# Cross-attention and a routed expert layer: the experts' 32 tiles in one pass, or 26 and 20 tiles in two

## The edit

The experts run in two phases. Groups 0 to 5 form the first, with 26 tiles of 256 rows, groups 6 and 7 the second, with 20 tiles of 128 rows; each phase has its own list and its own table. The tile loop is put into the same loop over slots, from slot 139 on (its first transpose at slot 137), so the norms, routing and listing of groups 6 and 7 and the second table lie between first-phase tiles. The steps before it (norms, logits, listing) move up by some four slots per group. The first phase's results are loaded back, added and stored from slot 167 on, among the tiles of the second phase; a fourth load-back buffer is there, SyncE stores in ScalarE's place, and all the adds are VectorE's. The rounded high parts of k and q are written by ScalarE in place of VectorE. The two hidden halves of a tile share one PSUM bank and one semaphore step.

```diff
-    LAST_SLOT = ALL + 3 * UNITS + 0
+    USUAL = {"x stats": -26, "x scalars": -24, "xn": -22, "cT": -16, "k": -15, "k low": -14, "xT": -13, "q": -12,
+             "q low": -11, "v": -7, "add bias": 12, "sums 0": 22, "sums 1": 24, "norm 0": 23, "norm 1": 25, "O": 26,
+             "x2": 27, "scalars": 28, "zn": 31, "twice": 32, "residual": 33, "zT": 34, "logits": 38, "shift": 39,
+             "exp": 40, "first": 41, "second": 42, "weigh": 43, "place": 46, "placed": 47, "list": 48}
+    SECOND_LAST = {"zn": 127, "twice": 128, "residual": 129, "zT": 130, "logits": 134, "shift": 135, "exp": 136,
+                   "first": 137, "second": 138, "weigh": 138, "place": 139, "placed": 140, "list": 141}
+    LAST = {"sums 0": 134, "sums 1": 136, "norm 0": 135, "norm 1": 137, "O": 138, "x2": 139, "scalars": 140,
+            "zn": 142, "twice": 143, "residual": 144, "zT": 143, "logits": 144, "shift": 145, "exp": 146,
+            "first": 147, "second": 148, "weigh": 148, "place": 149, "placed": 150, "list": 151}
+    TILES_FROM = 139
...
-    TILE, HALVES = 2 * C, 2
-    TILES = (2 * TOK + NE * (TILE - 1)) // TILE
+    PHASES = 2
+    GROUPS = (range(0, G - 2), range(G - 2, G))
+    HALVES = (2, 1)
+    PHASE_TOK = [len(r) * NT for r in GROUPS]
+    TILE = [C * h for h in HALVES]
+    TILES = [(2 * PHASE_TOK[q] + NE * (TILE[q] - 1)) // TILE[q] for q in range(PHASES)]
-    ZBUF, YBUF = 5, 8
+    ZBUF, YBUF, BACKBUF = 5, 8, 4
+    TOTAL_AT = (130, 151)
+    TABLE_AT = (131, 152)
+    BACK_FROM = TILES_FROM + TILES[0] + 2
+    LAST_SLOT = TILES_FROM + ALL_TILES + 4
+    def back_slot(g):
+        return BACK_FROM + 3 * g if g in GROUPS[0] else LAST_SLOT - 1
...
+            for s in range(TILES_FROM - 2, LAST_SLOT + 1):        # SyncE
+                ahead = range(0, ZBUF - 1) if s == TILES_FROM - 2 else (s - TILES_FROM + ZBUF,)
+                for i in ahead:
+                    if i < ALL_TILES:
+                        load_rows(i)
+                for g in GROUPS[0]:
+                    if back_slot(g) == s:
+                        load_back(g)       # g == 0: waits until the first phase's results are scattered
+                    if back_slot(g) + 5 == s:
+                        store(g)
+            for g in GROUPS[1]:
+                load_back(g)
+            for g in GROUPS[1]:
+                store(g)
...
+                if 0 <= i + 2 < ALL_TILES:                        # VectorE, i = s - TILES_FROM
+                    take_rows(i + 2)
+                    experts_at[i + 2] = take_weights(i + 2)
+                if 0 <= i < ALL_TILES:
+                    results(i, experts_at[i])
+                for g in GROUPS[0]:
+                    if back_slot(g) + 4 == s:
+                        add_back(g)
...
+                for g, k, b in rows_due(s):                       # GpSimd, one a slot, two for groups 6 and 7
+                    list_row(g, k, b)
+                i = s - TILES_FROM
+                if 0 <= i < ALL_TILES:
+                    pool.wait_ge(y_indexed, i + 1)
+                    pool.wait_ge(y_weighed, i + 1)
+                    for h in range(HALVES[phase_of(i)[0]]):
+                        pool.indirect_dma_start(y_list, ...)
```

More of the change, by code:

```diff
@@ new lines, in xattn_moe_kernel, with slot_of, due, rows_due @@
+    TILES_FROM = 139
+    def slot_of(what, g):
+        if g == G - 2 and what in SECOND_LAST:
+            return SECOND_LAST[what]
+        if g == G - 1 and what in LAST:
+            return LAST[what]
+        return g * UNITS + USUAL[what]
+    def due(s, what, first=0):
+        return [g for g in range(first, G) if slot_of(what, g) == s]
+    def rows_due(s):
+        found = []
+        for g in range(G):
+            a_slot = 2 if g >= G - 2 else 1
+            n = (s - slot_of("list", g)) * a_slot
+            found += [(g, (n + m) // BG, (n + m) % BG) for m in range(a_slot) if 0 <= n < 2 * BG]
+        return found
@@ new lines, in xattn_moe_kernel @@
+    TOK = B * T
+    PHASES = 2
[3 more added lines that the diff above has]
+    TILE = [C * h for h in HALVES]
+    PER_EXPERT = [-(-PHASE_TOK[q] // TILE[q]) for q in range(PHASES)]
+    TILES = [(2 * PHASE_TOK[q] + NE * (TILE[q] - 1)) // TILE[q] for q in range(PHASES)]
+    ALL_TILES = sum(TILES)
+    ROW, ROW_ID, ROW_W = C + 4, C, C + 1
+    W1_COLS, W_COLS = HF + FC, HF + FC + FC * C
+    SKIP = 100000.0
+    ZBUF, YBUF, BACKBUF = 5, 8, 4
@@ L56, in xattn_moe_kernel @@
     for s in range(LAST_SLOT + 1):
[L57 to L63, removed]
-            TURNS.append((s, "turn", s // BG - 1))
[L65 to L71, removed]
+        for what in ("cT", "k", "xT", "q", "v"):
+            SPARES += [(s, what, g) for g in due(s, what, 1)]
+        SPARES += [(s, "zT", g) for g in due(s, "zT")]
+        if s % BG == 0 and 1 <= s // BG <= G * HS:
+            TURNS.append((s, "turn", s // BG - 1))
+        for what in ("O", "logits", "place"):
+            TURNS += [(s, what, g) for g in due(s, what)]
+        TURNS += [(s, "total", q) for q in range(PHASES) if s == TOTAL_AT[q]]
     def spare_number(what, g):
@@ L177, in xattn_moe_kernel @@
         fill_small = sb("fill_small", [C, 6, NE])
[L178 to L185, removed]
@@ L348, in _, with load_rows @@
             load_shifted_side(G - 1, 1)
[L350 to L353, removed]
+            def load_rows(i):
+                q, n = phase_of(i)
+                if n == 0:
+                    sp.wait_ge(tiles_known, q + 1)
+                    for g in GROUPS[q]:
+                        sp.wait_ge(listed[g], 2 * BG * 16)
                 if i >= ZBUF:
@@ new lines, in store @@
+            def store(g):
+                sp.wait_ge(out_summed, g + 1)
+                sp.dma_start(out[g * BG:g * BG + BG].rearrange("b t c -> t b c"),
+                             y_back[g % BACKBUF][:, 1].rearrange("t (b c) -> t b c", b=BG)
+                             ).then_inc(out_stored[g % BACKBUF], 16)
+            for s in range(TILES_FROM - 2, LAST_SLOT + 1):
[8 more added lines that the diff above has]
+                        store(g)
@@ L370, in _ @@
+            for g in GROUPS[0]:
+                if back_slot(g) + 5 > LAST_SLOT:
+                    store(g)
+            for g in GROUPS[1]:
+                load_back(g)
+            for g in GROUPS[1]:
+                store(g)
+            for p in range(BACKBUF):
+                sp.wait_ge(out_stored[p], len(range(p, G, BACKBUF)) * 16)
         @block.tensor
@@ L489, in _, with turn_rows, hidden, back @@
                              ).then_inc(ob_spread, 1)
+            def turn_rows(i):
+                halves = HALVES[phase_of(i)[0]]
+                pe.wait_ge(z_loaded[i % ZBUF], (i // ZBUF + 1) * 16)
+                wait(pe, z_copied, i - 1)
+                for h in range(halves):
+                    last = nc.tensor.transpose(ps[:, BANK_Z + i % 2, h * C:(h + 1) * C], z_in[i % ZBUF][:, h, 0:C],
+                                               ident[:])
+                last.then_inc(z_turned, 1)
+            def hidden(i):
+                rows = TILE[phase_of(i)[0]]
+                pe.wait_ge(z_copied, i + 1)
+                pe.wait_ge(w_copied, i + 1)
+                wait(pe, gelu_done, i - 1)
+                for f in range(FC):
+                    last = nc.tensor.matmul(ps[:, BANK_HID + i % 2, f * rows:(f + 1) * rows],
+                                            w_now[i % 3][:, f * C:(f + 1) * C], z_cols[i % 2][:, 0:rows],
+                                            start=True, stop=True)
+                last.then_inc(hid_filled, 1)
+            def back(i):
+                q, n = phase_of(i)
+                if n == 0:
+                    pe.wait_ge(tiles_known, q + 1)
+                e = nc.tensor.value_load(tile_expert[q][0:1, n:n + 1], min_val=0, max_val=NE - 1)
+                pe.wait_ge(gelu_done, i + 1)
+                wait(pe, y_summed, i - 1)
+                for h in range(HALVES[q]):
+                    for f in range(FC):
+                        last = nc.tensor.matmul(ps[:, BANK_Y + i % 2, h * C:(h + 1) * C],
+                                                hid[i % 2][:, f, h * C:(h + 1) * C],
+                                                experts_w[:, bass.ds(e, 1), W1_COLS + f * C:W1_COLS + (f + 1) * C
+                                                          ].rearrange("p o c -> p (o c)"),
+                                                start=(f == 0), stop=(f == FC - 1))
+                last.then_inc(y_filled, 1)
             for s in range(LAST_SLOT + 1):
-                g, u = s // UNITS, s % UNITS
                 if s < ALL:
@@ L507, in _ @@
                     weighted_values(s - PV_LAG)
[L511 to L528, removed]
-                    pe.wait_ge(late_loaded, LATE_LOADS)
[L530 to L543, removed]
+                i = s - TILES_FROM
+                if i == -2:
+                    pe.wait_ge(late_loaded, LATE_LOADS)
```

(204 more changed lines are left out.)

272 lines of the change are left out of this document (97 added, 175 removed).

## The computation

```python
# x: (32, 100, 128) f32, ctx: (32, 1444, 128), 16 heads of 8, causal over T=100, E=8 experts, top 2
q = layernorm(x) @ Wq.T + bq;  k = ctx @ Wk.T + bk;  v = ctx @ Wv.T + bv
scores = q k^T / sqrt(8) + causal mask          # only the first 100 rows of ctx are ever seen
x = x + softmax(scores) v @ Wo.T + bo
xn = layernorm(x)
z = layernorm(xn) * ln_g + ln_b
w = top-2 of softmax(z @ rW + rb), divided by their sum     # per token, 8 experts
hid = gelu(z @ W1[e] + b1[e])                   # 128 -> 256
out = xn + sum over the two experts of w[e] * (hid @ W2[e] + b2[e])
```

## Where the time went without the edit

| | us |
|---|---|
| median of 3 runs | 446.4 (445.75 to 447.58) |
| profiled execution, its own time | 443.41 |
| its span | 441.5 |
| PE, DVE, ACT, POOL busy | 313.3, 272.8, 182.0, 201.4 |

### Its profile

One profiled execution on the slowest core, in us unless ns is written; L12 is line 12 of the kernel. 1 busy time (PEld: TensorE's weight loads), 2 busy tenths in 40 slices (PEclk: granted clock), 3 DMA queues, 4 the chain that ended last, 5 costly groups with the idle time before them and its releaser, 6 DMA issues.

```text
span 441.5 us, 10091 instructions
## 1 busy us (share of the span) xinstructions
PE 313.3 (71%) x3398; PEld 229.2 (52%) x3398; DVE 272.8 (62%) x798; ACT 182.0 (41%) x424; POOL 201.4 (46%) x303
## 2 busy tenths in 40 slices
PE   2218899999999999999999978130598999820000
PEld 1115566667676676776756745120487887720000
DVE  4635658779888899898887964546155565520321
ACT  2004355484484654735726425120465666500000
POOL 7890101030362561643706437467067777774121
PEclk9999999999999999999999985555599999985555
DMA  3488778898968988675772301011233334211552
GB/s 86 148 231 213 225 182 257 226 257 206 227 200 219 233 226 185 181 218 158 200 218 80 80 0 40 0 39 34 66 87 104 112 102 114 84 38 39 163 170 74
DMA packets 61666, 63.17 MB, mean 143 GB/s; under 512 B 9792, under 2 KB 58436, under 8 KB 61616
## 3 DMA queue, kind: packets, MB, share of 16 engines
q1 hardware_dynamic: 52518, 53.93, 45.3%
q0 software_dynamic: 5120, 6.69, 5.2%
q10 hardware_dynamic: 3978, 1.91, 1.6%
HBM read 40.00 MB, written 23.40 MB: 144 GB/s over the span
## 4 chain that ended last, share of the span: by engine, by line
PE 50%; DVE 15%; DMA 11%; POOL 10%; issue 9%; SPq 2%; ACT 1%; POOLq 0%; DVEq 0%; ACTq 0%
PE ps L439 10%; PE ps L376 8%; PE ps L523 5%; PE ps L535 5%; PE ps L420 4%; PE ps L379 4%; PE ps L423 4%; DMA z_in<-z_list 3%; POOL z_list L1154 3%; DMA v_all<-y_list 3%; DVE maxima L751 3%; POOL y_list L1172 2%; PE ps L463 2%; DMA out<-v_all 2%; PE ps L515 1%
## 5 line engine op out<-in xcount | busy, mean ns | idle before, releaser
L586 ACT ACTIVATE probs<-ps 100x400 f32<-100x400 f32 x128 | 64.0, 501 | 100.6 <-PE ps L423 100.2
L751 DVE TENSOR_REDUCE maxima<-ps 100x4 fp32r<-100x400 f32 x128 | 72.8, 572 | 34.1 <-PE ps L379 30.2
L1154 POOL DMA_INDIRECT z_list<-rows_out,row_at x64 | 64.3, 1004 | 28.4 <-issue 23.5
L376 PE MATMUL ps<-causal,ident_r 100*100 100x400 f32 x128 | 55.7, 435 | 0.9 <-DVE maxima L751 0.9
L1121 POOL TENSOR_TENSOR ln<-ln,minus_half 100x4 f32<-100x4 f32 x8 | 8.2, 1022 | 91.4 <-DVE ln L720 91.4
L439 PE MATMUL ps<-probs,v_all 100*32 100x100 f32 x1024 | 49.6, 266 | 0.0
L420 PE MATMUL ps<-shifts,picks 116*100 116x400 f32 x128 | 48.1, 376 | 0.0
L439 PE MATMUL ps<-probs,den_mask 100*32 100x100 f32 x1024 | 46.6, 255 | 0.0
L423 PE MATMUL ps<-q_blk,k_rows 128*100 128x400 f32 x128 | 45.2, 353 | 0.0
L379 PE MATMUL ps<-k_blk,q_rows 128*100 128x400 f32 x128 | 45.0, 351 | 0.0
L1172 POOL DMA_INDIRECT y_list<-cs_or_y,y_at x32 | 31.3, 978 | 22.6 <-DVE y_at L977 14.7
(11 more groups left out here) (179 smaller groups left out, 575.8 us busy)
## 6 DMA issues: line engine op xcount, KB each, us to landing
k_split<-k_part SPq DMA_DIRECT2D x32, 200.0 KB
q_split<-q_part SPq DMA_DIRECT2D x32, 200.0 KB
k_blk<-k_split SPq DMA_DIRECT2D x64, 100.0 KB, 3.8
q_rows<-q_split SPq DMA_DIRECT2D x16, 400.0 KB, 5.2
q_blk<-q_split SPq DMA_DIRECT2D x64, 100.0 KB, 2.2
k_rows<-k_split SPq DMA_DIRECT2D x16, 400.0 KB, 4.1
z_in<-z_list SPq DMA_DIRECT2D x32, 132.0 KB
v_all<-y_list SPq DMA_DIRECT2D x16, 200.0 KB
```

Of the source, the lines that this page charges most:

```text
L376: nc.tensor.matmul(bank, ident_r[:], causal[:].rearrange("p j t -> p (j t)"), start=True, stop=False)
L586: nc.scalar.activation(probs[:, s % 4].rearrange("p j t -> p (j t)"), ps[0:T, BANK_ST + s % 2, 0:NT], ACT.Exp).then_inc(exped, 1)
L751: nc.vector.tensor_reduce(maxima[:, N % 2, at:at + HS], ps[0:T, BANK_S + s % 2, 0:NT].rearrange("p (j t) -> p j t", j=HS), AX_X, ALU.max). ...
L1154: pool.indirect_dma_start(z_list, bass.IndirectOffsetOnAxis(row_at[:, BG * k + b:BG * k + b + 1], 0), rows_out[:, g % 2, k, b], None).then ...
```

## Timing with the edit

New time over old: 1.036, so slower.

The changed kernel takes 462.99 us (median of 4 runs, 460.36 to 467.51) against 446.07 us before (4 runs): a ratio of 1.036, with an interval of 1.030 to 1.042. The ratio leaves out the run of 467.51 us, an execution in a slower state. The forecast was 422 us. Slower by 17 us, and 41 us from the number predicted. The profiled execution after took 460.36 us, with a span of 458.6 us.

What follows compares the result with a forecast made beforehand. GpSimd was taken to pace the tiles: first scatter at 284 us, 113 us of scatters and list writes to near 397, 5 us for VectorE to 402, a 17 us tail, span 419, so 422 us, between 410 and 436.

Steps and rivals of the forecast that it cites:

- the start of the first scatter at 284 us: Start of the first-phase tiles: attention ends at 270.5 us, VectorE first routes groups 6 and 7, then the first scatter at 284 us.
- GpSimd paces the first phase: Tile loop: GpSimd sets the pace, a scatter of 128 rows costing it 1.28 us.
- The term of 87 us: First expert phase on GpSimd: its 52 scatters and the 16 list writes of groups 6 and 7 take 87 us.
- the term was 31 us: Second expert phase: 20 scatters at GpSimd's 1.28 us each, with 5 us added for VectorE.
- 1.2 us a tile: VectorE in the second phase: about 1.2 us a tile from its larger operations, plus some 1.4 us for each load-back.
- The tail, 17 us: After the last scatter: 2.1 us landing, some 5 loading two groups, 2 adds, 4 store and 4 closing, 17 us.
- The way to the other side: First phase: TensorE at 0.5 clock, 4 us a tile, plus 25 us routing chains; time about 455 us; slower 0.04.

## Looking back

### Why the prediction was wrong

The main cause: to make room for the overlap, the change also moved the attention's side work (norms, routing, listing) forward by four slots. There it crowds VectorE, for which TensorE then waits, and a group of attention (measured on the sixth) takes 32.9 us instead of 29.1. By the start of the eighth group 23.5 us are lost. With the old timetable put back and both expert phases kept, the kernel took 445.1 us in place of 463.0; with the new timetable alone put into the kernel before, that one took 466.1 us in place of 446.8. What the rest of the change brings without the timetable is 0.4% (0.9958, interval 0.9917 to 0.9999).

Point by point, the prediction's sum against the profiled span, and against the kernel with the old timetable put back, in us:

| | predicted | changed kernel | with the old timetable |
|---|---|---|---|
| first scatter starts at | 284 | 310.9 | 296.6 |
| first phase's 52 scatters and 16 list writes | 87 | 93.1 | 93.2 |
| second phase's 20 scatters | 31 | 41.6 | 42.3 |
| from the last scatter to the end | 17 | 13.0 | 12.6 |
| span | 419 | 458.6 | 444.7 |

- The step that failed was the first one, the start of the first scatter at 284 us: it took the end of attention, 270.5 us, from the trace of before and gave the moved steps no price. In the changed kernel TensorE's last attention matmul ended at 292.9 us. The softmax normalisation, 2 us of VectorE in slots 7 and 9 of a group, stayed where it was, and the routing and `x2` moved into slots 7 to 11. VectorE's work over a whole group fell by 0.6 us, but in the six slots 7 to 12 it rose from 9.7 to 12.5 us, while TensorE had only 10.45 us of its own to cover it with. They grew to 13.9 us, and the other ten by 0.3 us. The trace shows TensorE waiting for VectorE there: 1.3 us for a PSUM bank that the routing's first step empties, 1.0 us for the sum of attention and residual (`x2`), 0.6 us for the normalised values. The wait for `x2` was there before too, 1.1 us in another slot. From 60 us to the start of the eighth group all waits of TensorE are 4.2 us before the change and 20.6 us after, 16.4 of the 23.5 us; with the old timetable they are 4.1 us. The other 7.1 us are TensorE's busy time, for as many matmuls; some of it can be the granted clock, 0.99 in place of 1.00, and no run separates it.
- The rest of the miss in the start, some 12 us even with the old timetable, has two parts. The eighth group still starts 2.8 us late there, half of it in the seventh group, which took 30.7 us at a mean granted clock of 0.94, with TensorE at its lower level (0.50) for 2 us of it after a wait of 1.05 us. And the way from the attention's end to the first scatter was longer than allowed. In the changed kernel the sixth group's eight list writes run from 285.6 to 295.8 us and land 1.4 us later, and the first tile's rows are there at 300.6 us, 8 us after the last attention matmul. With the old timetable the list writes end at 277.8 us, and SyncE's first tile load waits for VectorE's table instead, until 282.8 us. In both kernels another 10 us pass from the rows' arrival to the first scatter (300.6 to 310.9, 286.0 to 296.6 us), and VectorE has routing and `x2` of the last two groups in its queue between the first tile's steps. The prediction named this routing, but its 284 us left too little time for it.
- That GpSimd paces the first phase was right: 93 us with hardly a gap, 1.28 us a scatter. The term of 87 us was 6 us short, of which 4.8 us are the last group's norm scalars, which GpSimd works out between the first two tiles.
- In the second phase the term was 31 us, 20 scatters at GpSimd's pace and 5 us for VectorE's adds, and 41.6 were measured. Not only the adds count: SyncE, which issues tile loads and the return in one order, held the loads up, and GpSimd stood idle. With the return moved behind the last tile these 20 scatters took 30.3 us. Even then the last nine were 1.79 us apart, as a tile took 1.8 us; the prediction gave VectorE 1.2 us a tile, from its operations alone, but VectorE also stands still between them, for TensorE and before it copies a tile's weights.
- The tail, 17 us, was sized too long by 4 us. The sum had 4 us for the last store and 4 us for closing, and no row shows the latter; after the last add 3.2 us were left for both.
- The way to the other side that the prediction named, TensorE at half its clock through the first phase, did not happen: 0.85 to 1.00 was granted in the 10 us windows between 310 and 380 us, and 0.64 at the lowest in the one from 380 us. The chance of 0.04 for slower rested on it, and left out the way that came.

Which of the moved steps costs most, the routing or `x2`, was not separated by a run. The trace points to the routing: from 60 us to the start of the eighth group TensorE waits 6.8 us for its first step, a wait that was not there before, and for `x2` 4.6 us in place of 4.2. The Trainium skill (Perfetto Trace Analysis, Optimization Strategy) says that interleaving regimes with different most-contended engines may improve performance. The runs agree only as far as the 0.4%: here both regimes leave their work to the same VectorE and GpSimd, and GpSimd got 72 scatters in place of 64.

### What to carry to other kernels

When side work is moved within a software pipeline, add up the busy time of each in-order engine slot by slot, not over the period: here a stretch in which VectorE had 2.1 us more work than TensorE (12.5 against 10.45 us) became 3.5 us longer, although VectorE had 3.6 us less to do in the slots before. A change in two parts (here an overlap and the earlier steps that make room for it) is to be priced in two parts, and the part that acts in every iteration first: the 3.8 us that the sixth group grew by, and the like in the others, outweighed all that the overlap brought. An overlap whose loads and returns share one in-order issuing engine starts new waits there, and part of what it hides comes back.

### What the runs showed of the hardware

In some executions TensorE's clock fell to its lower level after a stall of about a microsecond. In the kernel with the return at the end TensorE waits 1.36 us for the routing's first step in the sixth group, and then it is granted half its clock (1.2 in place of 2.4 GHz) for some 3 us, though it is busy again. Columns: stretch, length, then busy us of each engine, granted clock, DMA share and GB/s:

```profile
206.00:208.00 2.00, 1.01 (x18) 0.51 (x18) 1.93 (x5) 1.00 (x2) 1.21 (x2) 1.00 0.69 192
208.00:210.00 2.00, 1.63 (x19) 1.00 (x19) 1.75 (x6) 0.54 (x2) 0.00 (x0) 0.64 0.87 237
210.00:212.00 2.00, 2.00 (x14) 1.63 (x7) 0.77 (x2) 0.21 (x2) 0.00 (x0) 0.50 1.01 286
212.00:214.00 2.00, 1.86 (x26) 1.23 (x25) 1.90 (x6) 1.13 (x5) 0.00 (x0) 1.00 0.66 190
```

In the changed kernel's execution the same wait, 1.35 us, left the clock at 1.00, so a stall does not always bring the fall, and what decides it is open. The six crowded slots took 15.0 us at a mean clock of 0.89 in the one and 13.9 us at 1.00 in the other; before the change, with TensorE busy throughout, 10.45 us at 1.00. The lower clock of the seventh group with the old timetable looks the same: a wait of 1.05 us for `x2` at 202 us, then 0.50 from 206 to 208 us. From 60 us to the start of the eighth group the mean granted clock was 1.00 before, 0.99 in the changed kernel's profile, and 0.96 in that of the kernel with the return at the end, whose TensorE was busy 7.9 us longer there and whose eighth group started 6.0 us later.
